# A half's chain of tokens may start its next group's statistics and normalisation before its last turning and logits are done

**Trace summary.** The page is one execution under the profiler, slowest core; times in us unless marked ns, Lnnn a source line. Parts: engine busy times, 40 slices in busy tenths (PEclk is TensorE's granted clock), DMA queues, the critical chain, the costliest instruction groups (busy, mean ns, idle before and its releaser), DMA issues. The chain is left out here.

```text
span 2496.1 us, 32443 instructions
## 1 busy us (share of the span) xinstructions
PE 2432.6 (97%) x11640; PEld 1900.7 (76%) x11640; DVE 1304.5 (52%) x2380; ACT 741.0 (30%) x1165; POOL 800.9 (32%) x830
## 2 busy tenths in 40 slices
PE   7999999999999999999999999999999999999997
PEld 5656565466565654787878889898999899999987
DVE  3345646465747454564534454455545545545444
ACT  0322121122222212231223333343433333334333
POOL 1300031213031302120053443464444544435343
PEclk9999999999999999999999999999999999999999
DMA  4101111101111112223454554565554555545453
GB/s 162 53 9 47 46 60 42 44 28 41 43 35 51 50 44 85 93 85 127 141 158 140 186 190 148 174 199 167 168 176 167 195 178 181 159 148 196 155 174 111
DMA packets 141619, 290.62 MB, mean 116 GB/s; under 512 B 25575, under 2 KB 33767, under 8 KB 140513
## 3 DMA queue, kind: packets, MB, share of 16 engines
q1 hardware_dynamic: 97216, 181.91, 21.9%
q0 software_dynamic: 44320, 107.64, 13.4%
HBM read 233.54 MB, written 77.10 MB: 124 GB/s over the span
## 5 line engine op out<-in xcount | busy, mean ns | idle before, releaser
L59 PE MATMUL ps_exp<-xeT_hi,ew_hi 128*128 x1472 | 495.1, 336 | 0.0
L61 PE MATMUL ps_exp<-xeT_hi,ew_lo 128*128 x1472 | 485.0, 329 | 0.0
L60 PE MATMUL ps_exp<-xeT_lo,ew_hi 128*128 x1472 | 484.4, 329 | 0.0
L1527 POOL DMA_INDIRECT out<-yo,slots x160 | 220.1, 1376 | 276.4 <-DVE yo L1678 241.1
L61 PEld LDWEIGHTS ps_exp<-xeT_hi,ew_lo 128*128 128x128 f32 x1472 | 276.3, 188 | 10.2
L60 PEld LDWEIGHTS ps_exp<-xeT_lo,ew_hi 128*128 128x128 f32 x1472 | 276.8, 188 | 9.2
L59 PEld LDWEIGHTS ps_exp<-xeT_hi,ew_hi 128*128 128x128 f32 x1472 | 276.6, 188 | 8.9
L1661 DVE TENSOR_TENSOR gate_e<-ps_exp,sil_e 128x320 f32<-128x320 f32 (+3 forms) x184 | 99.3, 540 | 325.8 <-ACT sil_e L1627 325.8
L276 POOL TENSOR_SCALAR veps<-mv 128x2 f32<-128x2 f32 x64 | 24.0, 375 | 763.3 <-DVE mv L289 763.3
L998 PE MATMUL ps_att<-V,probsT 128*128 128x512 f32 x544 | 248.6, 597 | 3.0 <-ACT probsT L1090 3.0
L979 PE MATMUL ps_att<-xnT,QM 128*128 128x512 f32 (+3 forms) x640 | 245.1, 529 | 0.0
(11 more groups left out here) (205 smaller groups left out, 3870.7 us busy)
## 6 DMA issues: line engine op xcount, KB each, us to landing
w_raw<-in_L_ffn_w SPq DMA_DIRECT2D x98, 1024.0 KB, 5.4
A<-in_x SPq DMA_DIRECT2D x8, 1024.0 KB, 6.0
T<-in_x SPq DMA_DIRECT2D x16, 512.0 KB, 3.5
x<-A SPq DMA_DIRECT2D x16, 512.0 KB, 2.8
xn<-H SPq DMA_DIRECT2D x16, 512.0 KB, 3.1
xn2T<-T SPq DMA_DIRECT2D x16, 512.0 KB, 3.2
xT<-xn2T SPq DMA_DIRECT2D x8, 1024.0 KB, 10.8
x1t<-x SPq DMA_DIRECT2D x8, 1024.0 KB, 6.4
```

What stands on the lines that cost most here:

```text
L59: pe.matmul(out, lhsT[0], rhs[0], start=start, stop=False)
L60: pe.matmul(out, lhsT[0], rhs[1], start=False, stop=False)
L61: return pe.matmul(out, lhsT[1], rhs[0], start=False, stop=stop)
L1527: pool.indirect_dma_start(out=out, out_offset=bass.IndirectOffsetOnAxis(ap=slots[:, e, t, 0:1], axis=0), in_=yo[:, t, :], in_offset=None, ...
```

**Old kernel.**

| | before |
|---|---|
| median of 3 runs | 2495.98 us |
| the profiled execution's own time, and its span | 2498.25 us, 2496.1 us |
| TensorE busy | 2432.6 us (97%) |
| VectorE busy | 1304.5 us (52%) |
| ScalarE busy | 741.0 us (30%) |
| GpSimd busy | 800.9 us (32%) |
| first step of the shared expert on TensorE | at 1003.16 us |
| first turning of the routed experts on TensorE | at 1298.66 us |
| mean granted clock and TensorE busy, 900 to 950 us | 1.00, 48.92 us |
| mean granted clock and TensorE busy, 950 to 1000 us | 0.90, 44.47 us |
| mean granted clock and TensorE busy, 1000 to 1050 us | 1.00, 49.14 us |

**Task.**

```python
def xattn(inputs, context):             # inputs = layernorm(x)
    a = attention(inputs, inputs, inputs, Wq, Wk, Wv, causal=True) + inputs
    h = layer_norm(a, gamma, beta)                       # stats1, norm1
    c = attention(h, context, context, Wcq, Wck, Wcv, causal=False) + h   # 128 keys
    h = layer_norm(c, gamma, beta)                       # stats2, norm2
    f = relu(h @ W1 + b1)
    return relu(layer_norm(f + h, gamma, beta))          # stats3, norm3

x = x + xattn(layernorm(x), ctx)                         # x1
xf = layernorm(x)                                        # stats4, xn
scores = softmax(xf @ wg.T)             # logits, lmax: 32 experts in 8 groups
# the best 4 groups, in them the best 4 experts; each expert takes its first 640 tokens
y = sum over chosen experts of w * (silu(xe @ w1) * (xe @ w3)) @ w2
z = (silu(xf @ sw1) * (xf @ sw3)) @ sw2                  # shared expert
out = x + y + z
```

**Modification.** The wait of `stats1` on the `lmax` of the same half in the group before is replaced by one on its `xn`; `norm1a` now needs that group's `turn3b`, and `turn1a` its `lmax`. The semaphores in the engines' programs and the tokens themselves stay as they are; only the places that `token_places` gives to tokens can change.

```diff
@@ -670,11 +670,15 @@
             p = attended[g * GT + 2 * h + 1]
             at, place = clock.end(p) + HOP + 1.0, max(place, p)
             if g:
-                needs.append(("lmax", g - 1, h))
+                needs.append(("xn", g - 1, h))
         if i == 0 and h == 2:
             needs += [("lmax", g, 0), ("lmax", g, 1)]
             if g:
                 needs.append(("slots", g - 1, 2))
+        if name == "norm1a" and g:
+            needs.append(("turn3b", g - 1, h))
+        if name == "turn1a" and g:
+            needs.append(("lmax", g - 1, h))
         if (name, g, h) in turn_behind:
             needs.append(("place", turn_behind[name, g, h], 2))
         if name == "rank":
```

**Estimate beforehand.** The prediction took TensorE, busy 97% of the span, as the bound. It counted 8.6 us at somewhat under a half, less 0.5 us for new waits: 3.5 us won, giving 2492.5 us, range 2484 to 2501 us.

**After the run.** New time over old: 1.0015, so close to no change.

The changed kernel takes 2501.09 us (median of 22 runs, 2497.87 to 2503.85 us) against 2496.88 us for the kernel before run beside it (22 runs, 2493.12 to 2500.47 us). The ratio is 1.0015, with a 95% interval of 1.0008 to 1.0021: 2 to 5 us lost, clear of the measurement's noise though under 0.2%. The profiled execution took 2499.91 us, its span is 2498.1 us.

A forecast was written before the change was run, and what follows sets the result against it.

The forecast's parts named there:

- the sign of the small difference: Whole kernel: 3.5 us won; chances 0.38 for faster by over 0.2%, 0.42 within 0.2%, 0.20 slower by over 0.2%.
- The change adds no work: Where the change acts, no instruction is removed, added or shrunk; only tokens move between attention and shared expert steps.
- the end of the chains is not on the path: Last chains before the first expert (1299 us): they come some tens of us earlier, which wins about 0.
- the stall of 3.6 us: Between 940 and 1003 us, TensorE's wait for a normalised H; its going wins 3.6 + 5 = 8.6 us, somewhat under a half.
- new waits: Shifted tokens and denser attention chains load VectorE and ScalarE: new waits of 1 to 3 us as likely, counted as 0.5 us.
- a second stall like the first: Shifted tokens keep the 3.6 us stall and make another with the clock's drop: about 2504.5 us; slower by over 0.2%: 0.20.

**Why the prediction was wrong.**

The prediction was 2492.5 us (2484 to 2501 us), the measured time 2501.09 us, and the sign of the small difference was the other one.

**What held.** The change adds no work, and the end of the chains is not on the path: the last `lmax` came 42.5 us earlier (1155.3 instead of 1197.8 us), yet the routed experts' first turning started at 1298.70 us in the profile, against 1298.66 us before. The earlier start does win waits of TensorE along the attention. With both long waits described next repaired TensorE idled 3.3 us less than in the kernel before outside the last stretch (6.49 instead of 8.15 us between 150 and 571 us, 6.93 instead of 8.53 us between 571 and 940 us).

**The main cause.** The new placement makes two waits of TensorE longer, each by a token on an engine's list that the waited-for work does not need. (1) At the turning of group 5's inputs, `stats1` of the next group (1.5 us) and a normalisation (1.4 us) now stand on VectorE ahead of `lmax`, the last step of a half's chain; ScalarE waits for `lmax` ahead of the cast that TensorE needs, and TensorE's wait goes from 2.7 to 5.3 us. (2) At the shared expert's first inputs the store of x1 now stands on SyncE ahead of the loads of those inputs (`xT`) and waits for VectorE; the loads leave 6 us after the last scores are in, and TensorE's wait goes from 3.6 to 6.8 us. (These are single profiles; what the clock adds is told below.) The changed kernel stood at 1.0015 of the kernel before (1.0008 to 1.0021). With the store alone moved behind the loads it stood at 1.0000 (0.9991 to 1.0009), with the order at the turning alone put back at 1.0001 (0.9992 to 1.0010), and with both at 0.9977 (0.9967 to 0.9986), 5.9 us below the kernel before. So without the two collisions the change is a gain, and they turn it into a loss.

**The step that failed: the stall of 3.6 us would go if the chains were earlier.** The prediction had a wait of TensorE of 3.6 us for a normalised H, just ahead of the shared expert, and gave 8.6 us (3.6 of waiting, 5 of clock) for its going, at somewhat under a half. It never asked what stood ahead of H on VectorE. That was the split of the shared expert's first inputs, 2.3 us on VectorE behind 1.9 us on ScalarE, and that of a weight, 2.3 us, between the two halves of the normalisation. The splits stay in the program whatever the chains do; the change put another token behind them, and the wait was 6.8 us. Moving the inputs' split later in the kernel before took the wait from 3.6 to 1.4 us and the kernel to 0.9981 (0.9972 to 0.9990), 4.7 us by the ratio and 7.1 us by the medians. So 8.6 us was the right order of size for the whole stall, but an earlier chain alone could not win it.

**The term that was mis-sized: new waits.** They were counted with 0.5 us on average and 1 to 3 us each. The two that grew cost 2.6 and 3.2 us of idle time, 5.8 us together, about twice the idle time that the earlier start wins. The first of them, at the turning of group 5's inputs, was in the trace of the kernel before, as a part of the second largest sum of waits between 150 and 940 us (5.0 us for `xs_lo`, in two); the prediction left it out of its list. The prediction had named a second stall like the first as its way to a slower kernel, but only with the first one kept at its size.

**The clock.** By the rows, the clock drops to its lower level, 1.2 GHz, in the middle of or behind such waits: the eight products that take 3.60 us took 5.08 us behind the wait of 6.8 us, and 5.65 us behind the one of 3.6 us. So a wait twice as long did not cost more clock. In the kernel before the clock fell near 961.3 us, late in the wait, and TensorE then worked some 9 us at half; in the changed kernel it fell near 974.4 us, some 3 us ahead of the wait's end, and 3.6 us of work were left at half. Half of those times is lost, an estimate from these rows: 3.6 + 4.5 = 8.1 us for the stall before, 6.8 + 1.8 = 8.6 us for the one after. With the store put back the same place costs 2.9 + 1.7 = 4.6 us, and with both repairs, where the clock did not fall, 2.9 us. So much of the 5.9 us that both repairs win against the kernel before is won at this place, by a stall shorter than the old one and a clock that holds. The Trainium skill ("TensorE: Matmul & The Clock Gate", section "What's actually happening") says that the clock has only these two levels and that the point of the change is not tied to the kernel's start. The trace agrees with the two levels: the granted clock of 965 to 971 us in the kernel before is 0.50, and outside such stretches 1.00. It fits the second that one and the same wait of 2.6 us, near 108 us, had a drop behind it in five of the eight profiles and none in three.

**What stays open.** The two profiles by themselves don't show the loss. TensorE idled 2.8 us more in the changed kernel up to 1010 us, and still the routed experts' first turning starts at the same time (1298.70 and 1298.66 us). One reason is a drop of the clock that the change has no part in: the granted clock of 100 to 115 us is 0.89 in the kernel before and 1.00 in the changed kernel, 1.7 us; both profiles of the placement before have it, and three of the six of the changed one, behind a wait of 2.6 us that is the same in all eight. The other way, a drop near 1377 us (1365 to 1385 us: 0.91, in the kernel before 1.00) is most of the 2.0 us by which the two spans differ; all profiles but that of the kernel before have it. So the loss of 3.7 us (2.0 to 5.2, by the ratio of 22 runs; the medians differ by 4.2) is known from the runs, and its cause from the repairs, not from this pair. One half-clock stretch near 326 us, in all five profiles of the changed placement with the logits where it puts them and in neither profile of the placement before, could be 1.7 us of it. With the logits moved it was gone, but the time stayed, 0.9979 (0.9970 to 0.9989) beside 0.9977. With only the split of the shared expert's first inputs moved later in either kernel, the changed one stayed 5.8 us behind by the medians (4.2 us by the ratios); 0.6 us of it was idle time, and three drops of the clock that only its profile has, some 1.7 us each, are about the rest. How often each of these drops happens can't be told from one profile a kernel, so how the 5.9 us divide between waits and clock over many runs stays open too.

**What to carry to other kernels.**

In a kernel whose engines follow fixed lists, a looser dependency moves every later token, and its effect is decided by what then stands ahead of the few things that the bounding engine needs: look along each engine's list, the DMA-issuing one too, for a wait that the next needed step does not share. Before you count a stall as winnable, follow its chain one engine further than the row that names it: here "H" was a split of other inputs, and "probsT" was a store. When such a change comes out flat, repair the collisions one at a time and together: each repair alone gave 1.0000 and 1.0001, and only both showed 0.9977. And don't look for a loss of a few microseconds in one pair of profiles: a drop of the clock that the change has no part in is worth 1.7 us here.

**What the runs showed of the hardware.**

- In the changed kernel the clock fell with TensorE nearly without a gap: behind 16 input turnings, two pairs of H turnings, six products, a wait of 0.70 us and 16 logits products of 32 columns, the next eight products of 512 columns took 5.38 us instead of 3.60 us. This came at the same place in all five profiles with that order (granted clock of 320 to 335 us: 0.89), and not in the one with the logits later (1.00).
- An equal idle gap is not an equal loss. The wait of 2.7 us at group 5's turning had the clock's drop behind it in the profile of the kernel before (granted clock of 575 to 590 us: 0.89), and not in the four other profiles that have this wait (1.00), one of them of the kernel before with only a later split moved. The wait of 5.3 us at the same place had it in all three of its profiles (0.89).
